# New priorities in the list scheduler of a one-core vision-transformer kernel

## What was changed

The modelled duration of VectorE's part of the four score pieces goes from 0.65 to 0.75 us. The four constants of the base and all entries of `FIRST` get new values. No instruction is added or removed, no buffer and no dependence rule is changed; the order of the parts on the engines, and with it the ring bank of each, comes from the new values.

```diff
--- before.py
+++ after.py
@@ -113,10 +113,10 @@
     "projq": "pe 1 | act.norm3^ <pe.soft3 <pe.cls1; act .9 | pe.projq",
     "projk": "pe 1 | act.norm3^ <pe.soft3 <pe.cls1; act 1.1 | pe.projk",
     "keys": "act 1.3 | act.projk; pool 1.4 | act.projk",
-    "soft0": "pe .65 | act.projq act.keys pool.keys <act.soft3; dve 0.65 | pe.soft0; act 2.4 | dve.soft0 <dve.head1",
-    "soft1": "pe .65 | pe.soft0 act.soft0; dve 0.65 | pe.soft1; act 2.4 | dve.soft1 <dve.head2",
-    "soft2": "pe .65 | pe.soft1 act.soft1; dve 0.65 | pe.soft2; act 2.4 | dve.soft2 <dve.head3",
-    "soft3": "pe .65 | pe.soft2 act.soft2; dve 0.65 | pe.soft3; act 2.4 | dve.soft3 dve.head0",
+    "soft0": "pe .65 | act.projq act.keys pool.keys <act.soft3; dve .75 | pe.soft0; act 2.4 | dve.soft0 <dve.head1",
+    "soft1": "pe .65 | pe.soft0 act.soft0; dve .75 | pe.soft1; act 2.4 | dve.soft1 <dve.head2",
+    "soft2": "pe .65 | pe.soft1 act.soft1; dve .75 | pe.soft2; act 2.4 | dve.soft2 <dve.head3",
+    "soft3": "pe .65 | pe.soft2 act.soft2; dve .75 | pe.soft3; act 2.4 | dve.soft3 dve.head0",
     "sum0": "dve .2 | act.soft0 <dve.sum3; pool 1.1 | dve.sum0 <pool.sum3",
     "sum1": "dve .2 | act.soft1 dve.sum0; pool 1.1 | dve.sum1 pool.sum0",
     "sum2": "dve .2 | act.soft2 dve.sum1; pool 1.1 | dve.sum2 pool.sum1",
@@ -195,37 +195,37 @@
        "moe8", "moe9",
        "store")
 PAIRED = ("moe6a", "moe6b", "moe7a", "moe7b")
-SKEW, LAYER, ROUND, FEED = -10.2, -616.0, 561.4, 3581.4
+SKEW, LAYER, ROUND, FEED = -82.4, -634.4, 113.4, 4036.4
 HANDOVER = 0.15
 FIRST = {
     "pe": {
-        "cls1": -991, "cls2": -1904, "cls3": -3525, "embed": -57, "ffn0a": 2809, "ffn0b": -1357, "ffn1a": 280,
-        "ffn1b": 612, "gate": -3184, "init": 456, "mix2": 581, "mix3": -1279, "mix4": -1002, "mixc": -719,
-        "moe2": 1183, "moe3": -2724, "moe4": -5199, "moe6a": 1764, "moe6b": 966, "moe7a": -12, "moe7b": 2567,
-        "moe8": 2553, "moe9": 2338, "norm2": -3337, "norm3": -1617, "oh": -4634, "ohc": -2179, "ohg": -3813,
-        "out0": -833, "out1": 979, "patch0": 4518, "patch1": 3669, "patch2": -3977, "patch3": 3073, "patch4": 973,
-        "patch5": 335, "projk": -1090, "projq": -3539, "soft0": -693, "soft1": -1467, "soft2": -1485, "soft3": -753,
-        "xin0": 1380, "xin2": -2550,
+        "cls1": -1604, "cls2": -1949, "cls3": -4150, "embed": 646, "ffn0a": 2380, "ffn0b": -1810, "ffn1a": 869,
+        "ffn1b": 2149, "gate": -3417, "init": 346, "mix2": 1148, "mix3": -1682, "mix4": -2283, "mixc": -1368,
+        "moe2": 504, "moe3": -3110, "moe4": -5334, "moe6a": 1034, "moe6b": 954, "moe7a": -683, "moe7b": 2562,
+        "moe8": 2682, "moe9": 2155, "norm2": -3007, "norm3": -1946, "oh": -3981, "ohc": -2399, "ohg": -3821,
+        "out0": -1602, "out1": 1052, "patch0": 4653, "patch1": 2655, "patch2": -4285, "patch3": 3743, "patch4": 1,
+        "patch5": -848, "projk": -1012, "projq": -3857, "soft0": -1387, "soft1": -1583, "soft2": -2368,
+        "soft3": -891, "xin0": 1198, "xin2": -2090,
     },
     "act": {
-        "aff": -1377, "cls1": -392, "cls2": 336, "embed": -3842, "ffn0a": -703, "ffn0b": -467, "ffn1a": -1601,
-        "ffn1b": 1697, "init": -504, "keys": -448, "mix1": 758, "mix2": -326, "moe2": -82, "moe3": -839,
-        "moe4": -1957, "moe6b": 298, "moe8": -812, "norm2": 2024, "norm2n": 2330, "norm3": -634, "norm3n": 2195,
-        "oh": -2298, "ohc": 806, "projk": -1047, "projq": -1066, "rs0": 791, "rs1": 3416, "rs2": -973, "rs3": -1739,
-        "rsm": 2190, "soft0": -464, "soft1": -2381, "soft2": 465, "soft3": 2292, "xin0": -2928, "xin2": -294,
+        "aff": -1912, "cls1": 166, "cls2": 1474, "embed": -3636, "ffn0a": -307, "ffn0b": -1159, "ffn1a": -2608,
+        "ffn1b": 1828, "init": -1359, "keys": -7, "mix1": 782, "mix2": -1832, "moe2": -953, "moe3": 480,
+        "moe4": -1682, "moe6b": -532, "moe8": -467, "norm2": 1704, "norm2n": 2021, "norm3": 389, "norm3n": 2247,
+        "oh": -2216, "ohc": 449, "projk": -73, "projq": -1378, "rs0": 1731, "rs1": 3732, "rs2": -217, "rs3": -2063,
+        "rsm": 2303, "soft0": -381, "soft1": -2044, "soft2": 396, "soft3": 2818, "xin0": -3472, "xin2": -317,
     },
     "dve": {
-        "cls1": 2505, "cls2": 2516, "cls3": -3307, "clsv": -792, "embed": -1076, "gate": -1988, "head0": 3478,
-        "head1": -4307, "head2": 1252, "head3": -5151, "init": -2054, "init2": 3103, "mix1": 3390, "mix3": 1124,
-        "mix4": -3363, "mixc": 686, "moe1": -1274, "moe2": 5048, "moe3": -905, "moe4": -62, "moe6a": -4888,
-        "moe6b": 491, "moe7a": 1067, "moe7b": 428, "moe9": -3923, "nm2": 3705, "nm3": -591, "norm1": 168,
-        "norm1a": 470, "norm1b": -1004, "norm2": -205, "norm3": -237, "ohg": -2056, "out": 92, "out0": 672,
-        "out1": 329, "soft0": 115, "soft1": -404, "soft2": 953, "soft3": 186, "spread": 1471, "sum0": -1421,
-        "sum1": 1457, "sum2": -2386, "sum3": 390,
+        "cls1": 2271, "cls2": 2392, "cls3": -2361, "clsv": -592, "embed": -1316, "gate": -1206, "head0": 3384,
+        "head1": -4810, "head2": 1965, "head3": -6035, "init": -2452, "init2": 3405, "mix1": 2938, "mix3": 1190,
+        "mix4": -2754, "mixc": -22, "moe1": -1366, "moe2": 5674, "moe3": -1848, "moe4": -204, "moe6a": -6053,
+        "moe6b": 380, "moe7a": -51, "moe7b": 713, "moe9": -3511, "nm2": 3540, "nm3": -1491, "norm1": -182,
+        "norm1a": 190, "norm1b": -567, "norm2": -71, "norm3": -975, "ohg": -2225, "out": -458, "out0": 1154,
+        "out1": 787, "soft0": 179, "soft1": -955, "soft2": 98, "soft3": -204, "spread": 2010, "sum0": -1867,
+        "sum1": 2529, "sum2": -2939, "sum3": 1862,
     },
     "pool": {
-        "cls1": 3201, "clsx": -1909, "ffn": 1259, "keys": 1946, "norm3": -4261, "sum0": 2542, "sum1": -1755,
-        "sum2": -120, "sum3": 5097,
+        "cls1": 3235, "clsx": -1283, "ffn": 1971, "keys": 2395, "norm3": -4883, "sum0": 2628, "sum1": -1978,
+        "sum2": -205, "sum3": 3390,
     },
 }
 
```

## The computation

```python
h = tok(x)                                   # 28x28 patches @ W + b, class token, times position
h = h + attn(layernorm(h))                   # 4 layers, below
h = h + ffn(layernorm(h))                    # 16 experts, below

for d in range(4):                           # attn
    q, k = x @ Wq[d] + bq[d], x @ Wk[d] + bk[d]          # 8 heads of 16
    A = softmax(q @ k.T / 4, -1).mean(heads)
    A = where(triu & (A != 0), -inf, A)
    x = ln(x + softmax(A + exp(-0.1 * |i - j|), -1) @ x, g1[d], bt1[d])
    x = ln(x, g2[d], bt2[d])
    x = ln(x + relu(x @ W1[d] + b1[d]) @ W2[d] + b2[d], g3[d], bt3[d])

affinity = softmax(x @ gate, -1).T           # ffn: each expert takes its 8 best tokens of an image
gating, index = top_k(affinity, 8)
x_e = gelu(x[index] @ w1 + b1) @ w2 + b2
out[index] += gating * x_e
```

## Baseline

| what | before |
|---|---|
| time, median of 3 runs | 1083.88 us (1081.42 to 1088.66) |
| profiled execution, its own time | 1087.38 us |
| span of the profile | 1085.3 us, 21628 instructions |
| TensorE busy | 912.1 us (84%), x6360 |
| VectorE busy | 826.1 us (76%), x3060 |
| ScalarE busy | 845.4 us (78%), x3529 |
| GpSimd busy | 429.5 us (40%), x434 |
| chain that ended last | ACT 37%, DVE 30%, PE 23%, issue 4%, POOL 3% |
| granted TensorE clock, mean | 0.972 of full speed |

### Profiler output for the unedited kernel

One profiled execution on the slowest core, in us unless ns is written; L12 is line 12 of the kernel. 1 busy time (PEld: TensorE's weight loads), 2 busy tenths in 40 slices (PEclk: granted clock), 3 DMA queues, 4 the chain that ended last, 5 costly groups with the idle time before them and its releaser, 6 DMA issues.

```text
span 1085.3 us, 21628 instructions
## 1 busy us (share of the span) xinstructions
PE 912.1 (84%) x6360; PEld 627.3 (58%) x6360; DVE 826.1 (76%) x3060; ACT 845.4 (78%) x3529; POOL 429.5 (40%) x434
## 2 busy tenths in 40 slices
PE   6999999998888787889878888878787888879867
PEld 2444566555555565547665676555555555557745
DVE  0357787698888888895887868888888888897533
ACT  0466777979999999955787988999999999956543
POOL 2123243535545545531222434555555555532100
PEclk9999999999999999999999999999999999979888
DMA  9876533230000000030000000000000000000000
GB/s 298 257 249 217 164 126 125 88 112 11 1 2 2 2 1 1 2 91 1 2 1 21 1 12 11 1 2 1 1 2 2 1 1 2 1 1 1 1 20 21
DMA packets 35306, 50.34 MB, mean 46 GB/s; under 512 B 2039, under 2 KB 33016, under 8 KB 34808
## 3 DMA queue, kind: packets, MB, share of 16 engines
q1 hardware_dynamic: 32312, 42.91, 12.8%
q10 hardware_dynamic: 2880, 6.06, 1.7%
HBM read 46.83 MB, written 2.13 MB: 45 GB/s over the span
## 4 chain that ended last, share of the span: by engine, by line
ACT 37%; DVE 30%; PE 23%; issue 4%; POOL 3%; DMA 1%; ACTq 0%; SPq 0%; POOLq 0%; DVEq 0%
ACT P L829 16%; PE pp L1280 6%; DVE st L961 5%; DVE nn L1138 4%; DVE A L998 4%; ACT hT L880 3%; POOL P L680 2%; ACT r L751 2%; ACT xT L745 2%; PE ring L1436 2%; DVE r L975 2%; PE ring L1448 2%; PE S L1351 2%; ACT nn L751 2%; DVE nn L1130 2%
## 5 line engine op out<-in xcount | busy, mean ns | idle before, releaser
L829 ACT ACTIVATE P<-S,mx 128x65 f32<-128x65 f32 x1024 | 303.3, 317 | 32.0 <-DVE mx L1026 31.4
L680 POOL TENSOR_TENSOR P<-P,sm 128x520 f32<-128x520 f32 x128 | 136.4, 1065 | 269.1 <-DVE sm L991 268.5
L829 ACT ACTIVATION_READ_ACCUMULATOR P<-S,mx 128x1 f32 x1024 | 213.7, 209 | 0.0
L1436 PE MATMUL ring<-xT,w1s 128*128 128x264 f32 (+1 forms) x512 | 147.5, 408 | 26.8 <-ACT qT L745 24.0
L1448 PE MATMUL ring<-w2s,hT 128*128 128x128 f32 (+1 forms) x1280 | 158.3, 277 | 0.5 <-ACT Pc L840 0.5
L998 DVE TENSOR_REDUCE A<-P 128x65 f32<-128x520 f32 x128 | 138.0, 1078 | 23.7 <-POOL P L680 22.5
L1448 PEld LDWEIGHTS ring<-w2s,hT 128*128 128x128 f32 (+1 forms) x1280 | 140.2, 171 | 21.6 <-issue 10.9
L1280 PE MATMUL pp<-pix,wpm 128*128 128x512 f32 x288 | 135.9, 613 | 10.5 <-DMA pix<-x_main 9.6
L1351 PE MATMUL S<-kX,qT 64*64 64x260 f32 x1024 | 86.5, 407 | 65.8 <-ACT P L829 53.8
L1436 PEld LDWEIGHTS ring<-xT,w1s 128*128 128x128 f32 x512 | 91.3, 196 | 62.1 <-ACT qT L745 31.5
L880 ACT ACTIVATE hT<-ring,vec 128x256 f32<-128x256 f32 (+1 forms) x256 | 107.8, 474 | 9.1 <-PE ring L1436 9.0
(11 more groups left out here) (173 smaller groups left out, 1896.9 us busy)
## 6 DMA issues: line engine op xcount, KB each, us to landing
pix<-x_main SPq DMA_DIRECT2D x48, 768.0 KB, 4.7
out<-nn SPq DMA_DIRECT2D x16, 128.0 KB
row<-rows ACTq DMA_DIRECT2D x4, 384.0 KB, 4.5
wpm<-wp_main SPq DMA_DIRECT2D x1, 1152.0 KB
w1s<-w ACTq DMA_DIRECT2D x4, 256.0 KB, 4.9
w2s<-w ACTq DMA_DIRECT2D x4, 256.0 KB, 6.2
ew1s<-ew ACTq DMA_DIRECT2D x1, 1024.0 KB, 5.1
ew2s<-ew ACTq DMA_DIRECT2D x1, 1024.0 KB, 6.9
```

Of the source, the lines that this page charges most:

```text
L680: pool.tensor_tensor(P[g][:], P[g][:], sm[g][:].unsqueeze(2).broadcast_to([D, HEADS, SEQ]), ALU.mult).then_inc(p_mul.sem, 1)
L829: i = act.activation(P[g][:, k, :], S[:, k // 4, SEQ * (k % 4):SEQ * (k % 4 + 1)], ACT.Exp, bias=mx[g][:, k:k + 1], accum_out=sm[g][:, k:k ...
L1436: mm(ps[:, 0:width(j)], w1s[:, l, D * f:D * (f + 1)], zT[h][:, cols(j)], start=True, stop=True).then_inc(J.filled, 1)
```

## On the chip

The edit cost 8.4% of the run time.

The changed kernel takes 1176.75 us (median of 6 runs, 1171.53 to 1182.55) beside 1084.98 us for the kernel before (6 runs, 1081.42 to 1088.66): the ratio is 1.0841, with a 95% interval of 1.0793 to 1.089. It is 91.8 us slower with the same 21628 instructions.

The account below looks back on a forecast made before the run. The prediction took ScalarE to bound the kernel where the layers run full, with gains to be had outside that stretch. It summed 1083.9 - 10 - 2 + 3 = 1075 us, range 1057 to 1092.

Parts of the forecast that it names:

- The step that failed: Steady layer stretches: a gain of 2 us over all, as the modelled max reduction is longer and fewer pieces are misplaced.
- That ScalarE bounds the kernel where the layers run full: From 326 to 434 us ScalarE is busy 101.72 of 108 us, so an order can win at most about 6 us.
- The round change: From 434 to 543 us: earlier second-round statistics take back 10 us of ScalarE's 15.6 us of waits for VectorE.
- The tail: From 977 us, a dependent chain of expert work: first-round expert work may be pushed behind the second round, costing 3 us.
- The named way to the other side: Late first-round expert pieces holding single buffers stall the second round's layers; the 15.6 us of waits double, giving 1099 us.

## Looking back

### Why the prediction was wrong

Predicted were 1075 us, measured 1176.75 us: the wrong side, far outside the range of 1057 to 1092.

**The main cause** is the one part of the change that the prediction passed over in half a sentence: the modelled duration of VectorE's part of the score pieces, 0.75 instead of 0.65 us. With that number put back and all new priorities kept, the kernel took 1086.4 us beside 1086.3 for the kernel before (ratio 0.9999). With that number alone changed it took 1210.8 us. The build-time list scheduler decides by which part can start first, and only among equals by priority, so a tenth of a microsecond, 128 times, lands many later decisions in another place. The real duration didn't move (the reduction is 679 ns before and 681 ns after); only the order did. The scheduler's own model had the sign already: worked out in Python, its last part ends at 1131.6 us before and at 1168.1 us with the change.

**The step that failed:** "In the steady stretches I take a gain of 2 us over all, as the model's max reduction is longer and fewer pieces are misplaced." It took a longer modelled duration for a better order, though the measured 679 ns lie nearer to the old 0.65 us than to the new 0.75. In the plain layer cycle, nine units went from 216.6 to 261.0 us and six from 148.1 to 167.2, 63.5 us of the 92.6 us by which the spans differ.

**That ScalarE bounds the kernel where the layers run full, so that at most about 6 us of such a stretch can be won,** limits a gain, which no run here shows, and says nothing about the loss. ScalarE's 93% busy is a property of that order: the expensive engine stays fed because the waits of the others fit between its instructions. In the changed order ScalarE does the same work (206.3 against 202.5 us in these nine units) and is idle 55 us instead of 14, in waits of 1 to 3 us for VectorE and TensorE. A stretch that is full has little to win and much to lose from a reorder.

**The round change.** The second round's earlier due times were to take back 10 us of the 15.6 us in which ScalarE waits for VectorE's statistics. None of it came. Between the same two events around the round change the wait is 15.0 us with the change and 16.1 us before, and that stretch takes 132.6 instead of 114.4 us. With the new priorities and the old duration the kernel took 1086.4 us beside 1086.3, so this term was worth nothing there either (those priorities alone leave 758 of TensorE's 832 parts at their old place in the order). Its reasoning also mixed two waits. The 398 by which VectorE's part comes earlier belong to the first normalisation of the input, whose statistics go to a tile of their own (mvI). From 434 to 543 us the kernel before waits for that tile only this long (total us, times, longest):

```profile
ACT rsI L762 <- DVE mvI L966: 1.4, 2, 0.8
```

The 15.6 us are waits for the statistics of the later norms (mv). And while the second round's layers were brought forward by 448, its patch work was put back by 455 in the same line of constants, which the prediction left out.

**The tail.** A loss of 3 us was forecast; it was 5.9 us between the two spans, with ScalarE's busy time there nearly the same (63.12 and 62.71 us), and the two long waits beside its chain were still there (GpSimd's 21.6 us became 26.4, VectorE's 20.7 us stayed). The sign was right; what made the tail longer is open, as no run isolates it.

**The named way to the other side** (expert pieces that hold single buffers stall the second round, 1099 us) isn't what the trace shows for the larger part: 63.5 of the 92.6 us are lost in layer units without expert work.

**How the order costs the time.** There are three parts, and their sizes overlap. First, VectorE's busy time rose by 43.8 us without more work, as some instructions with two SBUF operands, or plain subtract-and-multiply ones, overlap a GpSimd instruction and end only when it has ended (a 0.23 us product took 1.15 us). All 137 that stretched in the changed kernel ended within 0.3 us after such an instruction, and what they took above their usual length is 100.4 us, against 55.3 us of 109 instructions before. With GpSimd's norm steps cut to a fifth in both kernels (128 of 640 columns, the rest of the scale and shift left out) the gap between them went from 91.8 to 63.1 us, so these steps carry about 29 us of it, their own latency included. The Trainium skill, "SBUF — State Buffer", section "SBUF: two separate sides", says that VectorE and GpSimd share a port pair under an exclusive lock, held for a whole instruction. This trace agrees for VectorE: the product ended 0.08 us after the GpSimd instruction. It agrees for GpSimd too, whose product took 1.52 us, not its mean of 1.06, when VectorE had started first. Second, TensorE's clock fell from 0.972 to 0.902 in the mean, and its busy time rose by 54.7 us. With extra matmuls that brought the last nine units from 0.87 back to 0.97, the gap between the two kernels was 90.2 us, known to several us: the low clock of the second round carries no large part of the loss, though some 10 us are not ruled out, and that of the first round (0.89 in units 9 to 14) was not tried. Third, what remains, some 60 us, is put down to the longer chain of dependences in the new order. About half of that stands in the scheduler's own model, which knows neither GpSimd's hold on VectorE nor the clock: with 0.65 us in both, the new order ends 32 us after the old one (1163.9 and 1131.6). The rest is argued from ScalarE's scattered waits, not shown by a run. Which of its misplacements matter was not isolated; it may be that no single one does.

### What to carry to other kernels

A small change to the numbers of a greedy list scheduler can give a very different order: a modelled duration moved by 0.1 us cost 8 to 11% here, while all new priorities under the old duration cost nothing. So when such numbers change, build both orders and compare the end times that the scheduler itself works out (36 us apart here, with the right sign), treat the result as a new order, take a wide range, and ask first how much the stretch that is now full could lose; then test the duration and the priorities apart. When busy time grows with the instruction counts unchanged, look at min, median and max of the grown lines (a kept median with a long maximum is a neighbour in the way), and check a low TensorE clock by filling its gaps before taking it for the cause.

### What the hardware showed that was not expected

GpSimd's elementwise instructions stopped VectorE's rather than sharing with it: 0.23 us became 1.15 us and five steps took 4.26 instead of 1.39 us. GpSimd's own mostly kept their length (a mean of 1065 ns before and 1060 ns after on line 680), but not when VectorE was first: the product that started 0.17 us after a VectorE sum of 0.77 us took 1.52 us. VectorE's instructions that read PSUM on line 1101 (at most 352 and 353 ns) and its statistics (a mean of 268 and 267 ns on line 961) didn't stretch.

TensorE's clock fell to half after short gaps: after 0.89 us of work in 4 us, with single waits of 0.88 and 2.23 us, it was 0.50 for the next 3 us. In the kernel before, where TensorE was busy 173.15 of 216.6 us in the nine units, it stayed at 1.00; in the changed kernel, at 200.06 of 261.0 us, it was 0.87. The Trainium skill, "TensorE: Matmul & The Clock Gate", section "What's actually happening", says that activity releases the throttle and idleness brings it back, between these two levels. The trace agrees with both levels and the direction.
